# A two-layer graph network: the last tiles in groups of two, groups taken up a tile sooner, and a third stretch of group units per tile from tile 30 on

### What does this kernel compute?

```
def _layer(h, e_h, src, dst, iso_mask, norm, W_r, W_sl, W_el):
    self_msg = jnp.where(iso_mask[:, None], h @ W_el, h @ W_sl)
    msg = (e_h + h[src]) @ W_r
    agg = jax.ops.segment_sum(msg, dst, num_segments=h.shape[0])
    return rrelu(agg * norm + self_msg)

x = _layernorm(x + _L0_gnn_ref(x, ..., src, dst, edge_type_200))        # x1
for W_r, W_sl, W_el in [(W_r1, W_sl1, W_el1), (W_r2, W_sl2, W_el2)]:    # two message layers
    h = _layer(h, e_h, src, dst, iso_mask, norm, W_r, W_sl, W_el)
x = _layernorm(x + h)
```

### What was edited?

Tiles 0 to 43 still form groups of four, eleven in all; tiles 44 to 49 now form three groups of two, so there are 14 groups in place of 13. A unit of a group of two has half the columns, and a stretch or a held piece then takes twice as many units. A group may be taken up by the second (and third) stretch of a pass one tile earlier than before. From tile 30 on there is a third stretch, of up to eight units of a group of four; it takes the places around the projection of x1 that the second stretch had, whose later pieces move between the count batches 4, 5 and 6. The third stretch's sum is made at the start of the next tile, where the second's was.

```diff
--- before.py
+++ after.py
@@ -76,34 +76,42 @@
 NTG = -(-C // TGRP)
 L0_LINKS = 37
 GT = 4
-NGR = -(-NT // GT)
+GSIZES = (4,) * 11 + (2,) * 3
+GAT = [sum(GSIZES[:g_]) for g_ in range(len(GSIZES) + 1)]
+NGR = len(GSIZES)
+GROUP_OF = [g_ for g_ in range(NGR) for _ in range(GSIZES[g_])]
 HOTS = 26
 NU = 4
-SLEN = 3 * NU
+THIRD = 30
+SLENS = (3 * NU, 3 * NU, 2 * NU)
 STRETCH, DONE_U = {}, [0] * NGR
 for t_ in range(6, NT):
-    for k_ in range(2):
+    for k_ in range(3 if t_ >= THIRD else 2):
         best = None
         for g_ in range(NGR - 1):
-            n_ = min(SLEN, t_ + 1 + k_ - DONE_U[g_])
-            if GT * g_ + GT + 1 <= t_ and n_ >= 2 and STRETCH.get((t_, 0), (NGR,))[0] != g_ and (best is None or n_ > best[0]):
+            w_ = GSIZES[g_]
+            n_ = min(SLENS[k_] * GT // w_, t_ + (1, 1 if t_ >= THIRD else 2, 2)[k_] - DONE_U[g_])
+            if GAT[g_ + 1] + (k_ == 0) <= t_ and n_ * w_ >= 2 * GT and STRETCH.get((t_, k_ - 1), (NGR,))[0] != g_ \
+                    and (best is None or n_ * w_ > best[0] * GSIZES[best[1]]):
                 best = (n_, g_)
-        if best is not None:
-            n_, g_ = best
-            STRETCH[t_, k_] = (g_, DONE_U[g_], DONE_U[g_] + n_)
-            DONE_U[g_] += n_
+        if best is None:
+            break
+        n_, g_ = best
+        STRETCH[t_, k_] = (g_, DONE_U[g_], DONE_U[g_] + n_)
+        DONE_U[g_] += n_
 STRETCHES = list(STRETCH)
 HELD, HELD_AT, HELD_TO = [], {}, {}
 for key_ in STRETCHES:
     g_, u_, e_ = STRETCH[key_]
-    for i_ in range(-(-(e_ - u_) // NU)):
+    nu_ = NU * GT // GSIZES[g_]
+    for i_ in range(-(-(e_ - u_) // nu_)):
         HELD_AT[key_ + (i_,)] = len(HELD)
-        HELD.append((key_, g_, u_ + i_ * NU, min(u_ + i_ * NU + NU, e_)))
+        HELD.append((key_, g_, u_ + i_ * nu_, min(u_ + i_ * nu_ + nu_, e_)))
     HELD_TO[key_] = len(HELD)
 
 
 def tiles_of(g):
-    return range(GT * g, min(GT * g + GT, NT))
+    return range(GAT[g], GAT[g + 1])
 
 
 PIECES, GROUP_TO = [], []
@@ -511,9 +519,10 @@
                 key, g, u0, u1 = HELD[n]
                 if n >= 2:
                     sp.wait_ge(s("held_done"), n - 1)
-                sp.wait_ge(s("at_stored"), 32 * GT * (g + 1))
-                sp.dma_start(held[:, n % 2, 0:GT * (u1 - u0) * TN].rearrange("p (t f) -> p t f", t=GT),
-                             counts[GT * g:GT * g + GT, :, u0 * TN:u1 * TN].rearrange("t p f -> p t f")).then_inc(s("held%d" % (n % 2)), 16)
+                w = GSIZES[g]
+                sp.wait_ge(s("at_stored"), 32 * GAT[g + 1])
+                sp.dma_start(held[:, n % 2, 0:w * (u1 - u0) * TN].rearrange("p (t f) -> p t f", t=w),
+                             counts[GAT[g]:GAT[g + 1], :, u0 * TN:u1 * TN].rearrange("t p f -> p t f")).then_inc(s("held%d" % (n % 2)), 16)
 
             def load_piece(m):
                 k, j, u0, u1 = PIECES[m]
@@ -557,6 +566,8 @@
                 if t < NT - 1:
                     store_x1(t)
                 load_held(t, 1, 2)
+                load_held(t, 2, 0)
+                load_held(t, 2, 1)
                 load_held(t + 1, 0, 0)
                 store_counts(t)
             store_x1(NT - 1)
@@ -872,9 +883,10 @@
                 if u1 > 2:
                     pe.wait_ge(s("hs_ready"), u1 - 2)
                 pe.wait_ge(s("held%d" % (n % 2)), 16 * (n // 2 + 1))
-                part = held[:, n % 2, 0:GT * (u1 - u0) * TN].rearrange("p (t u d) -> p t u d", t=GT, d=TN)
+                w = GSIZES[g]
+                part = held[:, n % 2, 0:w * (u1 - u0) * TN].rearrange("p (t u d) -> p t u d", t=w, d=TN)
                 for u in range(u0, u1):
-                    r = unit(per_tile(bank[6][:, 0:GT * TN], GT), part[:, :, u - u0, :], u, u == STRETCH[key][1], u == STRETCH[key][2] - 1)
+                    r = unit(per_tile(bank[6][:, 0:w * TN], w), part[:, :, u - u0, :], u, u == STRETCH[key][1], u == STRETCH[key][2] - 1)
                 r.then_inc(s("held_done"), 1)
 
             def x1_in(t):
@@ -953,21 +965,33 @@
                     if t + 1 < NT:
                         types(t + 1)
                     stretch(t, 1, 0)
-                    for j in range(4, BT):
-                        batch(t, j)
+                    batch(t, 4)
+                    if (t, 2) in STRETCH:
+                        stretch(t, 1, 1)
+                    batch(t, 5)
+                    if (t, 2) in STRETCH:
+                        stretch(t, 1, 2)
+                    batch(t, 6)
                 x1_in(t)
-                stretch(t, 1, 1)
+                if (t, 2) in STRETCH:
+                    stretch(t, 2, 0)
+                else:
+                    stretch(t, 1, 1)
                 x1_node(t)
-                stretch(t, 1, 2)
+                if (t, 2) in STRETCH:
+                    stretch(t, 2, 1)
+                else:
+                    stretch(t, 1, 2)
 
             def node_m(t):
                 n = NT + t
-                if t % GT == 0:
-                    pe.wait_ge(s("h_ready"), t // GT + 1)
+                g = GROUP_OF[t]
+                if t == GAT[g]:
+                    pe.wait_ge(s("h_ready"), g + 1)
                 if t >= 3:
                     pe.wait_ge(s("r1"), n - 2)
                     pe.wait_ge(s("h0"), 2 * (n - 2))
-                pe.matmul(node_bank(t)[0:TN, 0:ND3], hb[:, t // GT % 2, t % GT * TN:t % GT * TN + TN], wall[:, 1, :], start=True, stop=True)\
+                pe.matmul(node_bank(t)[0:TN, 0:ND3], hb[:, g % 2, (t - GAT[g]) * TN:(t - GAT[g] + 1) * TN], wall[:, 1, :], start=True, stop=True)\
                     .then_inc(s("nm"), 1)
 
             pe.wait_ge(s("self_used"), NT)
@@ -1195,7 +1219,7 @@
             def weights(t):
                 q = t % 2
                 if t >= 1:
-                    stretch_sum(t - 1, 1)
+                    stretch_sum(t - 1, 2 if (t - 1, 2) in STRETCH else 1)
                 v.wait_ge(s("dr_summed"), t + 1)
                 if t == 0:
                     v.wait_ge(s("gath_x"), 16 * C)
@@ -1276,11 +1300,12 @@
                 g = STRETCH[t, k][0]
                 m = STRETCHES.index((t, k))
                 v.wait_ge(s("held_done"), HELD_TO[t, k])
-                v.wait_ge(s("ev"), seq("node", GT * g + GT - 1) + 1)
+                w = GSIZES[g]
+                v.wait_ge(s("ev"), seq("node", GAT[g + 1] - 1) + 1)
                 if m >= 1:
                     v.wait_ge(s("st_read"), m)
-                a = acc[:, GT * g:GT * g + GT, 0:TN]
-                v.tensor_tensor(a, per_tile(bank[6][:, 0:GT * TN], GT), a, ALU.add).then_inc(s("st_read"), 1)
+                a = acc[:, GAT[g]:GAT[g + 1], 0:TN]
+                v.tensor_tensor(a, per_tile(bank[6][:, 0:w * TN], w), a, ALU.add).then_inc(s("st_read"), 1)
 
             def batch(t, j):
                 n = BT * t + j
@@ -1345,11 +1370,13 @@
                     normalise(t)
                     for j in range(4, BT):
                         batch(t, j)
+                    if (t, 2) in STRETCH:
+                        stretch_sum(t, 1)
                 if more:
                     terms(t + 1)
             node_in(0, NT - 1)
             node_out(0, NT - 1)
-            stretch_sum(NT - 1, 1)
+            stretch_sum(NT - 1, 2 if (NT - 1, 2) in STRETCH else 1)
             v.wait_ge(s("st_read"), len(STRETCHES))
 
             def finish(g):
@@ -1358,8 +1385,8 @@
                 v.wait_ge(s("piece_done"), GROUP_TO[g])
                 v.wait_ge(s("ev"), seq("node", tiles_of(g)[-1]) + 1)
                 if g >= 2:
-                    v.wait_ge(s("nm"), NT + GT * (g - 1))
-                v.tensor_tensor(per_tile(o, w), per_tile(bank[(1, 6)[g % 2]][:, 0:w * TN], w), acc[:, GT * g:GT * g + w, 0:TN], ALU.add)\
+                    v.wait_ge(s("nm"), NT + GAT[g - 1])
+                v.tensor_tensor(per_tile(o, w), per_tile(bank[(1, 6)[g % 2]][:, 0:w * TN], w), acc[:, GAT[g]:GAT[g + 1], 0:TN], ALU.add)\
                     .then_inc(s("sum_read"), 1)
                 v.wait_ge(s("sum_read"), g + 1)
                 v.scalar_tensor_tensor(o, o, SLOPE, o, ALU.mult, ALU.max).then_inc(s("h_ready"), 1)
```

### What did one profiled run look like?

How to read it: one execution, slowest core, us unless ns; L and a number is a source line. 1 busy time by engine, 2 the same in 40 slices (tenths; PEclk the granted TensorE clock), 3 DMA queues, 4 the chain that set the end, 5 groups by cost and what they waited for, 6 DMA issues and landing times. The chain is left out here.

```text
span 4382.6 us, 44262 instructions
## 1 busy us (share of the span) xinstructions
PE 2349.6 (54%) x15636; PEld 1681.3 (38%) x15636; DVE 1971.5 (45%) x4330; ACT 1221.6 (28%) x3215; POOL 1575.1 (36%) x1672
## 2 busy tenths in 40 slices
PE   0444545444545454545363544545354453889999
PEld 0333324233323332323242323323232332548887
DVE  5453535354535453535353544535343453642333
ACT  0232323233323232323232323323232332530000
POOL 5434444444444444343435253443425344000000
PEclk9665656666767676768676767768677776999999
DMA  6332323232323233323333232433333343346665
GB/s 155 106 103 73 104 79 107 84 111 76 122 75 125 83 112 92 117 87 124 96 101 114 96 120 89 131 92 128 101 111 121 94 138 101 124 127 210 214 213 176
DMA packets 265970, 507.43 MB, mean 116 GB/s; under 512 B 106240, under 2 KB 203832, under 8 KB 245921
## 3 DMA queue, kind: packets, MB, share of 16 engines
q1 hardware_dynamic: 197394, 383.10, 26.2%
q0 software_dynamic: 53600, 114.17, 10.0%
q10 hardware_dynamic: 14752, 7.26, 0.6%
HBM read 406.54 MB, written 97.84 MB: 115 GB/s over the span
## 5 line engine op out<-in xcount | busy, mean ns | idle before, releaser
L602 POOL DMA_INDIRECT arena<-rows,srcw x1617 | 1530.0, 946 | 2105.5 <-PE bank L927 1599.7
L848 PE MATMUL pair<-arena 128*128 128x250 bf16 x2500 | 425.0, 314 | 1135.5 <-issue 606.9
L1170 DVE TENSOR_TENSOR arena<-bank,idx 128x2000 bf16<-128x2000 bf16 (+3 forms) x700 | 564.0, 855 | 594.2 <-PE pair L848 363.7
L624 ACT ACTIVATE arena<-pair 99x264 f32<-99x264 f32 (+2 forms) x410 | 285.4, 713 | 1895.2 <-remote 1302.6
L848 PEld LDWEIGHTS pair<-arena 128*128 128x128 bf16 x2500 | 261.3, 110 | 1324.6 <-issue 742.1
L825 PE MATMUL pair<-arena 128*125 128x200 bf16 x1650 | 286.0, 343 | 567.5 <-issue 362.8
L726 ACT ACTIVATE arena<-arena,wexp 128x125 f32<-128x125 bf16 x1650 | 483.3, 385 | 1.6
L861 PE MATMUL bank<-arena 125*128 125x500 bf16 (+1 forms) x1950 | 478.7, 395 | 2.3 <-issue 1.9
L825 PEld LDWEIGHTS pair<-arena 128*125 128x125 bf16 x1650 | 249.5, 205 | 574.6 <-issue 376.7
L927 PE MATMUL bank<-arena 128*125 128x130 f32 x3300 | 456.3, 296 | 1.9 <-issue 1.8
L927 PEld LDWEIGHTS bank<-arena 128*125 128x125 f32 x3300 | 420.3, 201 | 30.2 <-issue 2.4
(11 more groups left out here) (243 smaller groups left out, 2168.9 us busy)
## 6 DMA issues: line engine op xcount, KB each, us to landing
arena<-counts SPq DMA_DIRECT2D x104, 812.5 KB, 4.4
counts<-arena SPq DMA_DIRECT2D x50, 1562.5 KB, 5.3
arena<-counts SPq DMA_DIRECT2D x112, 500.0 KB, 3.5
arena<-dst SPq DMA_DIRECT2D x50, 1056.0 KB
arena<-etype SPq DMA_DIRECT2D x50, 1056.0 KB
arena<-rows,srcw POOLq DMA_INDIRECT x1617
arena<-counts SPq DMA_DIRECT2D x11, 750.0 KB, 4.2
arena<-counts SPq DMA_DIRECT2D x23, 250.0 KB, 2.8
```

Of the source, the lines that this page charges most:

```text
L602: pool.indirect_dma_start(out=rows[:, q, c, :], out_offset=None, in_=rows0, in_offset=bass.IndirectOffsetOnAxis(ap=srcw[:, q, c:c + 1], ax ...
L624: act.activation(o, i, ACT.Copy).then_inc(s("ev"), 1)
L848: r = pe.matmul(group_of(n, gi), ohl[:, sl, gi * GC + c, :], ohm[:, sl, gi * GC + c, :], start=(c == 0), stop=(c == GC - 1))
L1170: return v.tensor_tensor(hot_.rearrange("p c (j t) -> p c j t", t=2), iotap[:, 0:w].rearrange("p (j t) -> p j t", t=2)[:, None, :, :].broa ...
```

### How long did it take before?

| what | value |
|---|---|
| time, median of 3 runs | 4384.98 us (4369.14 to 4408.03) |
| the profiled execution's own time | 4384.62 us |
| its span in the trace | 4382.6 us |
| mean granted TensorE clock, share of full speed | 0.751 |
| PE busy | 2349.6 us (54%) |
| DVE busy | 1971.5 us (45%) |
| ACT busy | 1221.6 us (28%) |
| POOL busy | 1575.1 us (36%) |

### Did it help?

Run time went up by 0.62%.

| what | before | changed |
|---|---|---|
| time, median | 4388.44 us (14 runs, 4369.14 to 4408.03) | 4417.37 us (14 runs, 4404.42 to 4428.27) |
| ratio to before | 1 | 1.0062 (95% interval 1.0045 to 1.0078) |
| span of the profiled execution | 4382.6 us | 4407.3 us |
| PE busy | 2349.6 us | 2417.8 us |
| mean granted TensorE clock | 0.751 | 0.750 |

The account below looks back on a forecast made before the run. The prediction took PE's run after the loop and the tile ends, where DVE waits for PE, as what counts: 4385 us, less 25 us after the loop, plus 6 us in it, gives 4366 us, range 4322 to 4412 us.

Parts of the forecast that it names:

- the part after the loop loses about 25 us: PE's run after the last tile, 127.7 us long, where left-over lower units are finished, should lose about 25 us.
- the run of 99 matmuls of tiles 44 to 47: After the loop, this 21.30 us run would go: 21 us off, about 2 us back for one more group's hand-over.
- the other groups: After the loop, these keep about 25 fewer units of 0.64 us each, but only 6 us was counted for them.
- 0.3 us more per tile for 20 tiles, 6 us: At each tile's end from tile 30 on, the added work would lengthen the loop by 6 us in all.
- waits of about 1 us among the count batches 4 to 6: Late in each tile, PE waits of about 1 us would take in some of the third stretch's work.
- the place: The third stretch lies behind DVE's 27.96 us stop before L1283, so that stop cannot take in its work.
- The way to the other side: Each of 20 tiles longer by a 2.71 us piece and 0.68 us sum: 4428 us; slower by over 1% had chance 0.16.

### Why was the prediction wrong?

The prediction was 4366 us, faster, with a range up to 4412 us; the measured time was 4417.37 us, slower by 0.62% (interval 0.45 to 0.78%).

**The main cause.** The third stretch's matmuls stand at the end of the tile, around the projection of x1, where DVE has finished and waits for PE's last unit before the next tile can begin. There their PE time goes almost wholly into the time of the kernel. From the transpose of x1 to the next tile's first DVE work it was 2.13 us before and 4.52 us after, in the mean of tiles 30 to 45; with tiles 46 to 48 that is 44 us more, where the loop grew by 50 us. The whole tile grew less than its end, from 76.82 to 78.06 us in these two executions, so the proof is the cut. With most of the third stretch's matmuls cut from 500 to 125 columns, and every load, wait, sum and instruction kept, the ratio to the kernel before fell from 1.0062 to 0.9974, 39 us (29 to 48 us by the intervals), where 41 us of PE time had been cut.

**Right: the part after the loop loses about 25 us.** It had 127.7 us before and has 102.5 us now. The prediction had taken off the run of 99 matmuls of tiles 44 to 47 and counted little for the other groups, since PE already waited about 1 us per group there for DVE's activation. The waits after bear that out: they are 17.2 us in all now and were 11.3 us, with fewer units to fill them. Its terms were less exact than their sum: by the kernel's tables the other groups of four keep 11 units fewer after the loop and not about 25, and tiles 44 to 47 keep 36 fewer, three more than the 33 of that run.

**Wrong: 0.3 us more per tile for 20 tiles, 6 us.** This is the step that failed: the loop grew by 50 us between the two traces, 2.5 us for each of the 20 tiles. The prediction saw that DVE waited 1.98 us for PE's last units at a tile's end, and still reckoned that waits of about 1 us among the count batches 4 to 6 would take in the new work. But only the second stretch moved between the batches. The third stretch took its old places, after batch 6, and has 9 to 24 matmuls there where the second had at most 15. A wait that ends with PE is no room for PE work: it is the sign that PE is the path. At 2.71 us for a piece of twelve matmuls, the mean of 9.4 more matmuls per tile would have been 2.1 us, near the 2.39 us that the traces show.

**Right about the place, with a term left out.** The prediction put the third stretch behind the tile's long stop of DVE, 27.96 us in the tile that it read, and that holds. Its sum has no term for the first stretch, which gave units away to the later ones: from tile 30 on it has 146 four-tile units and had 211. With 49 us of PE time cut from the first stretch there, the kernel was about 14 us faster than the changed one (4 to 24 us by the intervals). So moving units from the first stretch into the third gave back only a part of what they cost, 0.3 us per microsecond against 0.95, as far as that run tells: it was made on another chip, and the cut lowered the granted clock to 0.732 from 0.748, so the 0.3 may be too low. The sum has no term for the tiles before 30 either, where the sooner start puts units at the end of some tiles, in tiles 24 and 28 with an end of 6.66 us in place of 0.12; what that cost is not told apart from the spread of the executions.

**The way to the other side was named, with too high a price.** A whole piece and its sum in each of 20 tiles, 3.39 us, would have made 4428 us. It was about 2.5 us per tile, the loop's 50 us over 20 tiles, so the result lies nearer to this case than to the forecast.

**The other two parts of the change.** With the groups of two alone the ratio to the kernel before was 1.0008 (0.9989 to 1.0027). With the sooner start beside them it was 1.0019 (1.0001 to 1.0037), with the third stretch beside them 1.0040 (1.0022 to 1.0058), and with all three 1.0062. So the third stretch is the largest part: put beside the other parts it cost 14 us without the sooner start and 19 us with it. What the sooner start costs is hardly above what these runs can tell.

### What carries over to other kernels?

Before work is moved into an engine's idle time, look at what ends each wait at the very place where it goes. If the next stage's engine waits there for this engine, the work costs nearly its full time, however low the mean busy share is: PE was busy for 54% of the span here, and a microsecond of matmuls put at the tile's end still cost 0.95 us. A part after a loop that gets shorter says nothing by itself; the loop has to be priced per pass with the same rows, and the pass as a whole, since a longer end can come with a shorter middle.

### What did the runs show of the hardware?

**The price of a matmul at the full clock.** A matmul of 500 columns with its weight load took 0.213 us in a row of them: in the part after the loop, 144 of half the columns took 15.71 us, 0.109 us each, and in the kernel before 99 of 500 columns took 21.30 us, 0.215 us each with the end of the last one. With the third stretch narrowed to 125 columns, a matmul was 0.157 us shorter than one of 500, so about 0.056 us. In these rows time goes with the columns down to 125, and the weight loads stay hidden. The Trainium skill's page TensorE: Matmul & The Clock Gate, section Back-to-back issue gap, has N/2.4 + 2.5 ns for a single matmul's gap, an estimate of 211 ns for 500 and 55 ns for 125 columns; the traces agree. The same section puts pairs of weight load and matmul at about 131 ns for 512 columns; the rows here have 213 ns for 500, and they decide.

**A tile with a gather takes almost twice as long.** Windows of the kernel before, two whole tiles, the first with a gather on POOL and the second, the loop's last but one, with none (busy us and instructions of each engine, granted clock, DMA share, GB/s):

```profile
3660.80:3739.40 78.60, 37.47 (x278) 25.82 (x276) 34.67 (x74) 23.12 (x60) 31.21 (x33) 0.76 0.36 114
3739.40:3781.10 41.70, 36.14 (x280) 24.50 (x278) 34.55 (x73) 23.62 (x62) 0.00 (x0) 1.00 0.33 100
```

The work of PE, DVE and ACT is nearly the same in both, and the tile takes 78.6 us in place of 41.7 us. During a gather PE at times starts one matmul only every 2.1 us, waiting for nothing that the profile shows, as here in the timeline of PE before:

```profile
3157.26 0.25 PE L825 MATMUL pair<-arena 128*125 128x200 bf16 x1 [2.14 <-issue]
3159.36 0.33 PE L825 MATMUL pair<-arena 128*125 128x200 bf16 x1 [1.86 <-issue]
3161.46 0.33 PE L825 MATMUL pair<-arena 128*125 128x200 bf16 x1 [1.77 <-issue]
```

In the tile with the gather of the two windows above the granted clock is 0.76 of full speed in the mean, between its levels of 1.2 and 2.4 GHz, and 1.00 in the tile without one. That the gather is what holds the engines up is read from these rows alone; no run here took it away, and what each engine lacks in that time stays open.
